# Two score banks, a turned attention output and parked gates in a Mamba, attention and expert kernel

**Profiler page.** The page is one execution under the profiler, slowest core; times in us unless marked ns, Lnnn a source line. Parts: engine busy times, 40 slices in busy tenths (PEclk is TensorE's granted clock), DMA queues, the critical chain, the costliest instruction groups (busy, mean ns, idle before and its releaser), DMA issues. The chain is left out here.

```text
span 1117.3 us, 9176 instructions
## 1 busy us (share of the span) xinstructions
PE 780.9 (70%) x3056; PEld 486.8 (44%) x3056; DVE 577.3 (52%) x580; ACT 485.9 (43%) x899; POOL 387.2 (35%) x209
## 2 busy tenths in 40 slices
PE   5576775667857757787857787757786675550997
PEld 1244443445424435444525444525443444440665
DVE  1497963446523415633425533425866979940443
ACT  2666424224443335543335534335566464310443
POOL 0265532224412203421203421203544556605223
PEclk9787766657867656887556878656896896565999
DMA  5634300530005300000800000800025034333000
GB/s 140 248 132 159 145 1 0 191 122 1 19 0 184 110 20 1 1 1 4 309 0 1 1 0 4 309 0 1 1 85 219 1 117 187 133 93 96 16 23 22
DMA packets 34280, 86.44 MB, mean 77 GB/s; under 512 B 6947, under 2 KB 13466, under 8 KB 34202
## 3 DMA queue, kind: packets, MB, share of 16 engines
q1 hardware_dynamic: 32954, 83.20, 21.3%
q0 software_dynamic: 1280, 2.66, 0.7%
HBM read 82.66 MB, written 4.80 MB: 78 GB/s over the span
## 5 line engine op out<-in xcount | busy, mean ns | idle before, releaser
L423 POOL TENSOR_TENSOR hc<-hst,bc 128x1024 f32<-128x1024 f32 x128 | 302.0, 2360 | 593.2 <-DVE hst L890 520.1
L551 ACT ACTIVATE dA<-delta,m_A_s 128x511 f32<-128x511 f32 x256 | 176.1, 715 | 371.7 <-DVE hst L890 365.7
L890 DVE TENSOR_TENSOR_SCAN hst<-dA,bank 128x1024 f32<-128x1024 f32 x128 | 292.1, 2282 | 2.6
L1202 PE MATMUL bank<-ident,hc 128*128 128x128 f32 x1024 | 180.7, 336 | 38.5 <-POOL hc L423 38.5
L925 DVE TENSOR_REDUCE nmax<-bank 128x1 f32<-128x384 f32 (+3 forms) x44 | 28.3, 643 | 321.3 <-PE bank L1125 321.3
L1202 PEld LDWEIGHTS bank<-ident,hc 128*128 128x128 f32 x1024 | 156.4, 178 | 70.9 <-POOL hc L423 48.2
L881 DVE TENSOR_TENSOR bank<-bank,bc 128x1024 f32<-128x1024 f32 x128 | 157.2, 1228 | 13.6 <-ACT bank L540 5.0
L1125 PE MATMUL bank<-arena 128*128 128x32 f32 (+5 forms) x576 | 142.6, 395 | 7.5 <-ACT arena L619 3.0
L1125 PEld LDWEIGHTS bank<-arena 128*128 128x128 f32 (+1 forms) x576 | 94.8, 241 | 35.2 <-issue 23.7
L1289 PE MATMUL bank<-ident,arena 128*128 128x128 f32 x160 | 36.5, 365 | 63.9 <-ACT arena L629 28.3
L1289 PEld LDWEIGHTS bank<-ident,arena 128*128 128x128 f32 x160 | 25.5, 189 | 81.9 <-issue 50.1
(11 more groups left out here) (205 smaller groups left out, 943.3 us busy)
## 6 DMA issues: line engine op xcount, KB each, us to landing
bc<-crows SPq DMA_DIRECT2D x128, 512.0 KB, 8.8
bc<-in_w SPq DMA_DIRECT2D x1, 4096.0 KB, 12.8
xin<-in_xT SPq DMA_DIRECT2D x8, 256.0 KB, 5.1
sorted_rows<-in_blank SPq DMA_DIRECT2D x1, 1584.0 KB, 7.6
arena<-sorted_rows SPq DMA_DIRECT2D x1, 1320.0 KB, 7.0
conv<-in_m_cw SPq DMA_DIRECT2D x2, 512.0 KB, 3.6
crows<-prow SPq DMA_DIRECT2D x8, 64.0 KB, 1.6
out_rows<-zs,target POOLq DMA_INDIRECT x24, 2.2
```

The source lines that it names most:

```text
L423: pool.tensor_tensor(hc[:, g % HCRING], hst[:, g % HRING], bc[:, p, 1], ALU.mult) \
L551: act.activation(dA[:, g % RING, j, 1:], delta[:, h, 1:], ACT.Exp, scale=M[mamba_of(c)]["A"][:, h, n:n + 1]).then_inc(sems["dA"], 1)
L890: dve.tensor_tensor_scan(hst[:, g % HRING].rearrange(flat), dA[:, g % RING].rearrange(flat), bank[:, DB:DB + 2, :].rearrange(flat), 0.0, A ...
L1202: last = pe.matmul(bank[:, YB, P * j:P * j + P], hc[:, g % HCRING, n, P * j:P * j + P], ident[:], start=False, stop=s % PAIRS == PAIRS - 1 ...
```

**Timings so far.**

- three runs: 1120.17, 1120.97, 1122.46 us; median 1120.97
- the profiled execution: 1119.09 us, of which the span of the instructions is 1117.3 us
- first scan starts: 44.05 us
- scans of blocks 0 to 7: 44.05 to 978.3 us
- behind them: routing and experts, to 1117.3 us
- busy in the span: PE 780.9 (70%), DVE 577.3 (52%), ACT 485.9 (43%), POOL 387.2 (35%)
- mean granted clock of PE: 0.735

**Task.**

```
x = x + L0_attn(_layernorm(x))   # a Mamba block, then attention with 4 heads, then a gated FFN (341 wide)
x = x + L0_ffn(_layernorm(x))    # exact GELU between two ternary-weight products (512 wide), layer norm after the GELU
x = x + L1_attn(_layernorm(x))   # a second Mamba block
x = x + L1_ffn(_layernorm(x))    # 8 experts, each token to its best one
```

**Change tried.** Eight edits, all in the frame and beside it; routing and the experts stay.

1. **Two score banks.** Fill n uses TB7 or SB6 in turn for its scores and for its turned probabilities. Scores wait for the copy of the fill before the last (`a_tc`, done - 2), no longer for exponentials. The fills start two half slots apart as before; maxima, exponentials, turning and copying, and the product with the values follow 1, 2, 3 and 4 half slots behind.
2. **The output made turned.** Each fill's product with the values is made at once, values as weights (32 columns), probabilities moving (128 columns), into a bank of its own, PVB = 2, with features on partitions. The four turnings at the end and their copy go. Instead DVE takes one reciprocal over 128x512 (the sums spread over the 32 columns of each head), PE turns it, ACT copies it, DVE multiplies once.
3. **Bank 2 leaves the state product.** In steps 25 to 84 (SINGLE) `drive` and `scan` work on one state at a time in bank 1: product, scan, product, scan, each 128x512.
4. **Ring of four for the decays** (RING 3 to 4).
5. **Parked gates.** z and the gate products are copied out of the bank as they come; the visits then work in SBUF, with nothing of PE inside. The products with the ternary weights are parked with the layer norm's scale, and the four GELUs run behind one another in SBUF.
6. **Scaling behind the GELU on POOL.** Four `tensor_scalar` of 128x512 on POOL in place of ACT's four diagonals; PE turns by 16 transposes in place of 16 matmuls.
7. **New slots.** Attention starts one half slot earlier (A0 9 to 8), the feed-forward part five (F0 14 to 9); HEAD and TAIL move by up to three.
8. **One semaphore for two pairs** of states in the transfers of B and C.

The core of the diff:

```diff
-DU, DB, YB, HB, FB5, SB6, TB7 = 0, 1, 3, 4, 5, 6, 7
-RING = 3
+DU, DB, PVB, YB, HB, FB5, SB6, TB7 = 0, 1, 2, 3, 4, 5, 6, 7
+RING = 4
...
+A_START = (6, 8, 10, 12, 14, 16, 18, 20, 22, 24, 26)
+A_LAG = dict(max=1, exp=2, turn=3, copy=3, pv=4)
...
+SINGLE = range(25, 85)
...
-                            pool.wait_ge(sems[f"bc{p}"], 32 * (g // STEPS + 1))
+                            pool.wait_ge(sems[f"bc{p // 2}"], 64 * (g // STEPS + 1))
...
+                if f == FAT["scale"]:
+                    pool.wait_ge(sems["f_hr"], i + 1)
+                    for j in range(QB):
+                        pool.tensor_scalar(gs[:, j], gs[:, j], hvar[:, j:j + 1], None, ALU.mult) \
+                            .then_inc(sems["f_scale"], 1)
...
             def silus(c, i):
...
                 if c is not None:
                     act.wait_ge(sems["park"], 2 * c + 2)
                     act.activation(xs_pair(c), xs_pair(c), ACT.Silu).then_inc(sems["xs"], 1)
+                    act.wait_ge(sems["zp"], 2 * c + 2)
+                    act.activation(zs[:, c % 2], zs[:, c % 2], ACT.Silu).then_inc(sems["zs"], 1)
...
-                        act.activation(gs[:, j], bank[:, FB5, :], ACT.Gelu, scale=rs1[:, j:j + 1],
-                                       accum_out=hsum[:, j:j + 1]).then_inc(sems["f_gelu"], 1)
+                        act.activation(gs[:, j], bank[:, FB5, :], ACT.Copy, scale=rs1[:, j:j + 1]) \
+                            .then_inc(sems["f_fcp"], 1)
+                if f == FAT["gelu"]:
+                    act.wait_ge(sems["f_fcp"], QB * (i + 1))
+                    for j in range(QB):
+                        act.activation(gs[:, j], gs[:, j], ACT.Gelu, accum_out=hsum[:, j:j + 1]).then_inc(sems["f_gelu"], 1)
...
             def scan(g):
+                if g in SINGLE:
...
+                    dve.tensor_tensor_scan(hst[:, g % HRING, 0], dA[:, g % RING, 0], bank[:, DB, :], 0.0, ALU.mult, ALU.add) \
+                        .then_inc(sems["half"], 1)
+                    dve.wait_ge(sems["half"], halves_before(g) + 2)
+                    dve.tensor_tensor(bank[:, DB, :], bank[:, DU, :], bc[:, p, 0, 1], ALU.mult).then_inc(sems["dbu"], 1)
...
+                    dve.tensor_tensor_scan(hst[:, g % HRING, 1], dA[:, g % RING, 1], bank[:, DB, :], 0.0, ALU.mult, ALU.add) \
+                        .then_inc(sems["scan"], 1)
...
+                    dve.reciprocal(rbc.rearrange("p (j h n) -> p j h n", j=QB, h=N_HEADS),
+                                   psums[:].unsqueeze(3).to_broadcast([P, QB, N_HEADS, HD])).then_inc(sems["a_rec"], 1)
...
                         else:
-                            pe.wait_ge(sems["a_exp"], exps_before)
+                            pe.wait_ge(sems["a_tc"], done - 2)
```

More of the change, by code:

```diff
@@ L223, in build @@
                 "tern", "scaled", "taps_in", "conv_w",
-                "dbu", "scan", "dA", "hc", "yacc", "dub", *(f"bc{p}" for p in range(PAIRS)), "crow_out",
-                "raw", "park", "z", "zs", "xs", "xp", "prow", "dt", "spa", "spe", "spl", "delta", "du",
+                "dbu", "half", "scan", "dA", "hc", "yacc", "dub", *(f"bc{p}" for p in range(PAIRS // 2)), "crow_out",
+                "raw", "park", "z", "zp", "zs", "xs", "xp", "prow", "dt", "spa", "spe", "spl", "delta", "du",
                 "n_cen", "n_sq", "n_var", "n_log", "n_rs", "n_xl", "n_sq2", "n_rms", "n_log2", "n_rs2", "n_xn",
@@ L492, in gate_silu, with z_park @@
                     act.wait_ge(sems["f_turn"], QB * i)
-                act.activation(gs[0:rows, j], bank[0:rows, FB5, :], ACT.Silu).then_inc(sems["f_gs"], 1)
-            def silu_z(c, h):
+                act.activation(gs[0:rows, j], bank[0:rows, FB5, :], ACT.Copy).then_inc(sems["f_park"], 1)
+            def z_park(c, h):
                 act.wait_ge(sems["z"], 2 * c + h + 1)
@@ L741, in _ @@
             park(0, 1)
+            z_park(0, 0)
+            z_park(0, 1)
             silus(0, None)
@@ L1279, in attention @@
                     done = len(FILLS) * i + n + 1
-                    if a == turn_slot(n):
-                        pe.wait_ge(sems["a_exp"], exps)
+                    if a == A_START[n] + A_LAG["pv"]:
+                        pe.wait_ge(sems["a_tc"], done)
+                        if n == 0:
+                            pe.wait_ge(sems["a_vc"], i + 1)
+                            if i == 0:
+                                pe.wait_ge(sems["scan"], SINGLE[0])
+                            else:
+                                pe.wait_ge(sems["a_norm"], i)
+                        for t in range(j + 1):
+                            for at, hd in enumerate(heads):
+                                last = mm(bank[HD * hd:HD * hd + HD, PVB, P * j:P * j + P], vs[:, t, HD * hd:HD * hd + HD],
+                                          probT[:, n % 2, keys * at + P * t:keys * at + P * t + P], t == 0, t == j)
+                        last.then_inc(sems["a_pv"], 1)
@@ L1282, in attention @@
+                    if a == A_START[n] + A_LAG["turn"]:
+                        pe.wait_ge(sems["a_exp"], exps)
+                        for at in range(len(heads) * (j + 1)):
+                            last = pe.transpose(bank[:, score_bank(n), P * at:P * at + P], prob[:, n % 2, P * at:P * at + P],
+                                                ident[:])
+                        last.then_inc(sems["a_t"], 1)
+                    if a == A_START[n]:
                         if n == 0:
                             pe.wait_ge(sems["a_kc"], i + 1)
-                        elif n - 1 in LAST_FILL:
-                            pe.wait_ge(sems["a_norm"], QB * i + j)
-                        else:
-                            pe.wait_ge(sems["a_tc"], done - 1)
```

250 lines of the change are left out of this document (120 added, 130 removed).

**Forecast.** Blocks 1 to 5 lose time in waits, PE, ACT and DVE taking turns. Span 1117.3 - 251.7 (those blocks) - 7 (block 6) + 4.6 (start) = 863 us, median 867; range 815 to 945.

**Outcome.** Change in run time: -19.4%.

The changed kernel takes 903.25 us (median of four runs, 899.45 to 906.87) against 1120.57 before: a ratio of 0.806, with a 95% interval of 0.802 to 0.809. The forecast was 867 in a range of 815 to 945: right in sign and range, 36 us too low. The profiled execution took 906.87 us, the slowest of the four, and its span was 905.1.

What follows compares the result with a forecast made beforehand.

Steps and rivals of the forecast that it cites:

- Two banks and the ring of four: Blocks 1 to 5: 7.9 us per fill becomes 5 over two steps; saving nothing up to 321.3 us.
- the prediction's sign of being wrong: Row maxima of the fills: the prediction is wrong if one still waits 3 us or more in most fills.
- Work of DVE: DVE in blocks 1 to 5: +0.37 us a one-bank step, 3.4 a block gained by blocks 2 to 5.
- The prediction's 15 us over four sequences: DVE's reciprocal over 512 elements: 4.5 us each, against a reciprocal at a product's price, 15 us higher in all.
- Work of PE: PE in blocks 1 to 5: work at the upper clock level stays as before, 372.1 us together.
- one of the prediction's own signs of being wrong: PE in the blocks: the prediction is wrong if PE is busy for over 100 us a block.
- I expect the upper level for most of the time: PE's clock in the blocks: mostly upper level without the long waits; granted clock above 0.85 in blocks 2 to 4.
- the 14.5 us a block: Idle time added to each of blocks 1 to 5, from DVE's in blocks 0 and 6: 72.5 us together.
- PE at today's pace: Rival: PE's clock alternates as now, blocks 1 to 5 keep PE's busy times; 919 to 955 us, chance 0.14.
- Largest of the remaining stalls, some 8 us a block: Turn of a block: GELU's 5.3 us burst on ACT, then POOL's scalings of 5.1, exceed 4 us of slack.
- Start and block 0: Ahead of the blocks: table load and park about +2 us, second pair 2.6, together +4.6; block 0 stays.

Runs made afterwards that it cites:

- run 1: Against the changed kernel, a fill's scores wait again for all exponentials of the fills before, both score banks staying: 953.95 us.
- run 2: Against the changed kernel, the ring of decays goes back from four to three, nothing else: 914.52 us.
- run 12: Against the changed kernel, GELU reads its four products from the bank again in place of parked copies: 911.84 us.
- run 8: Against the changed kernel, SiLU's table and the first x's SiLU come ahead of z's parks, and the first drive waits for its own pair alone: 898.9 us.
- Run 4: Against the changed kernel, PE adds up only the first state of each pair in all 128 steps: 893.83 us.
- run 3: Against the changed kernel, DVE's second product covers 16 columns in place of 512 in the 60 one-bank steps: 894.2 us.
- run 9: Against the changed kernel, GELU and what follows stand one half slot later, behind the attention's copies and exponentials in ACT's list: 888.65 us.
- run 7: Against the changed kernel, POOL's four scalings after the GELU are left out: 903.65 us.

**Why the prediction was right, and where it was short.**

*Two banks and the ring of four.* Right in kind: the maxima wait 105.6 us in place of 321.3, though not below 80. 15 of the 44 still wait 3 us or more, against 41 before, so the prediction's sign of being wrong (most of them) did not come. Runs 1 and 2 price the order of the lanes at 50.7 us and the ring at 11.3, each taken away with all the rest in place; with run 12's 8.6 these are 71 of the 217 us. The parks of z and of the gates, the output made turned and the norm in one piece were not undone one by one, so how the other 146 divide stays open, as does what the parts are worth without one another. The longest waits were forecast around the GELU, at the turn of a block. PE's longest stops in blocks 3 and 4 are there (4.98 us), but the longest wait of a maximum in block 3 is 25 us ahead of the turn, where PE has had work since 399.0 us without a stop over 0.8 us:

```profile
405.56 0.56 DVE L955 TENSOR_REDUCE nmax<-bank 128x1 f32<-128x384 f32 x1 [6.18 <-PE bank L1154]
```

*Work of DVE.* Right: busy for 77.1, 76.6, 77.3, 77.4 and 69.2 us in blocks 1 to 5 against 79.4, 78.5, 79.1, 79.1 and 69.7. Half a scan took 1.21 us (1.2), a product 0.70. The reciprocal took 3.35 where I extrapolated 4.5: 6.5 ns an element and not 8.5. The Trainium skill (VectorE: DVE Perf Modes, the walkthrough of the 8-slice pipeline) gives the reciprocal a repeat count of 8; the trace has 4.8 times a product of the same shape (3351 against 699 ns), and the measurement decides. The prediction's 15 us over four sequences are 4 x (4.5 - 0.67); with the measured times they are 4 x (3.35 - 0.70) = 10.6.

*Work of PE.* Right: 60.1, 78.7, 85.9, 86.4 and 63.8, together 374.9 us, against 372.1. But PE was busy for 101.0 us in block 3, and over 100 us in a block was one of the prediction's own signs of being wrong. It points at the next step.

*The clock.* This is the step that failed: "I expect the upper level for most of the time" was followed by a sum with PE's work all at the upper level. The granted clock in blocks 2 to 4 came out near what I said (0.88, 0.85, 0.88, where I said above 0.85), but a clock of 0.85 over block 3's 101 busy microseconds is 15 us of added time. The blocks of run 8 show that such time lengthens a block whose work and idle time stay the same. It comes to 37.6 us in blocks 2 to 4 and had to stand in the sum beside the idle time. With 5.9 us more idle time than assumed, and 2.0 less work than the sum had there (251.0 against 78.5 + 87.7 + 86.8 = 253.0), that is the 41.5. That the idle time came near the 14.5 us a block is in part luck, since these were DVE's idle times in blocks 0 and 6 and not PE's. The rival "PE at today's pace" was the same thing at 0.69 to 0.72, and too dark by 16 to 52 us.

The Trainium skill (TensorE: Matmul & The Clock Gate, psum-queue depth-cycling) says that small gaps between groups of products that cycle through banks make the clock go back and forth. The trace agrees in part: the clock changes level eight times in block 3, with PE's stops at 4.98 us or less. That the gaps make it fall is not shown, as one fall (at 358 us) had hardly any gap ahead of it and one stop in block 1 had both outcomes. Run 4 bounds the reading: PE's list is not the only bound, as less than half of what PE is spared in blocks 2 to 4 shows in the whole time. Runs 1, 3 and 9 show others: the lanes' order, DVE and the place of the visit. What makes up PE's remaining 15 to 17 us of idle time a block was not taken apart.

*GELU and POOL.* "Largest of the remaining stalls, some 8 us a block" was half right. The visit on ACT was one, 3.7 us a sequence to be had by its place (run 9). POOL's scalings, 1.56 us each and within my bounds, cost nothing (run 7). The product with C behind them at the start of block 4 began 2.9 us earlier without them (433.55 in place of 436.42 us), and PE's additions there stood at 438.6 us in both traces.

*Start and block 0.* The start came out 8.0 us later where I said 4.6, and block 0 was 7.0 us shorter where I said it stays; the two misses lie on opposite sides. Of the 8.0, 6.3 lie ahead of the first `delta` (44.16 against 37.89 us), where I took 2 for the visit, and 1.7 in the first drive's wait for its pairs (5.88 against 4.21), where I took 2.6. In ACT's list x's SiLU, which PE needs next, now follows both parks of z and the table load; run 8 changes this and the wait for the second pair together, and brings `delta` back to 38.12. Block 0 was shorter because DVE hardly waits in it for its normalizations any more: 5.6 us before, 0.5 with the later first scan, and 2.9 in run 8 with the early one.

**What to carry to other kernels.**

A time at the upper clock is no forecast of a busy PE: put its work over the granted clock that you expect into the sum, beside the idle time. A stop of a few microseconds can be paid again behind it at half speed, but the same stop was paid in one trace and not in another. Look for what stands behind a table load in ACT's list, and put what other engines wait for ahead of it: that was worth more here than any work taken off an engine. A block's length in a single trace moved by up to 8 us with no change in its program; judge an edit of that size by several runs.

**What the runs showed of the hardware.**

- A reciprocal over 128x512 took 3.35 us, over 128x16 0.25.
- The product that spreads 16 columns over 512 (`L965`) took 1.31 us, each time beside a product of POOL and with both operands in SBUF. Other DVE products of that shape, with one operand in a bank, took 0.67 to 0.70. Which of these makes the difference is not shown.
- POOL's scaling by a column took 1.56 us for 128x512, its product of two tensors of that shape 1.27.
- A block of one program took 93.4 us at a mean granted clock of 0.79 and 85.4 at 0.89, with PE's idle time the same (17.3 and 17.4 us).
- Behind the same stop of 2.8 us PE was granted the lower level in one trace and the upper one in another (0.50 and 1.00 over the next 16.18 us).
- In four runs of the changed kernel the time followed the mean granted clock: 899.45 us at 0.836, 906.87 at 0.822.
